# One layer of an audio tower on one core: a row split, low parts, a weight maximum and the last output moved in a hand-written order

## The chip, the core and the metric

The kernel runs on one core of one Trainium2 chip. The metric is the device time of one execution in microseconds. The core has five engines: TensorE (PE, whose weight loads stand as PEld), VectorE (DVE), ScalarE (ACT), GpSimd (POOL) and SyncE (SP, which here only issues transfers). Each engine runs its own list of instructions in order. They wait for each other through semaphores.

## The reference

`x` is 32 sequences of 750 frames with 8 channels. Patches of 16 frames with stride 8 give 92 tokens a sequence, of 128 features. All is float32.

```python
h = patches(x) @ tok_W + tok_b                        # (32, 92, 128)
# attention part, on layernorm(h)
n   = layernorm(h); xn = n / max(norm(n)/sqrt(128), 1e-5) * ln_g
act = silu(xn @ uv_w.T + uv_b)                        # u (256), v (256), base (128)
q, k = rope(base * gamma + beta)                      # two rows of gamma and beta
kernel = square(relu((q @ k.T + w_bias[toeplitz]) / sqrt(128)))
h = h + (u * (kernel @ v)) @ o_w.T + o_b + n
# last part, on layernorm(h) = y over all tokens
x_scale = 448 / max|y| ;  w_scale = 448 / max|weight|
h = h + fp8(y * x_scale) @ fp8(weight * w_scale) / (x_scale * w_scale)
```

The scale of the last part needs the largest magnitude over all tokens, so its products can begin only when every group has its second layernorm.

## The kernel before

Features lie on the 128 partitions where a matrix product contracts over them. The 32 sequences are taken in 8 groups of 4 (368 tokens, three tiles of 128, 128 and 112 rows). Most products of the projections are done in three passes: a high part of each operand in a rounded format (`fp32r`) and a low part that is the difference to the full value. `rawh`/`rawl` are these parts of the projection weights `wuv`, used by group 0; `wuvh`/`wuvl` those of the centred weights, used by the others; `xnTh`/`xnTl` those of the transposed normalised tokens.

Every engine has its order written out by hand, step by step. In step k, for group k: the scores (L382), the bias sum on DVE (`scores_with_bias`), relu and square on ACT, the value products kernel x v (L535, two halves of features), the gates on DVE (`gate(g, 0)` and `gate(g, 1)`), and the output product (L566). In the same step group k+1 has its projections and its rotation (`rotate`, `rotate_rest` on DVE after the cosine and sine products `pcos` and `psin` on POOL), group k+2 is normalised and transposed, group k+3 gets its tokens (L450) and first statistics, and group k-1 its second layernorm. Only the order in which each list was written sets what runs first; there is no planner.

What the change touches, with the lines of the profile:

- Start. `row_in` brings `rowf`, a row of all biases. DVE's `split_row` (L927, L928) splits it in high and low parts, into `row2`: first the token bias, then 384 more elements behind `rows_ready`. `first_statistics`, `first_means`, `first_variances` (L1114 to L1129) give POOL its input `powin`; POOL answers with a power (L870, L871, L877); `gains` (L1101) and `offsets` (L983) prepare the normalisation. `ropes_of_beta` (L945, L946) prepares `tq` and `tk`. POOL computes `rawl` (L826) and `centring` (L874). PE's `centre` makes the centred weights, and DVE's `low_weights` (L938) their low parts.
- Steps. `low_bits` (L1135) makes `xnTl`; the second half of the value products waits for it, since both use `kv_ps[1]`. `WEIGHT_STEP` is the step in which the maximum of the last weight is taken: `weight_maximum` (L951) on DVE, `spread` (L362) on PE, `weight_largest` (L955) on DVE. `weight_scale`, `scale_weight` (L965, L966) and `quantise_weight` (L971 to L973) follow later.
- End. `last_steps` on DVE for group 7: the last join, statistics, gates by tile (`gate_last_tile`, L998), joins by tile (`join_tile`, L1075). On PE `output_by_tile` (L415).

## Time and profile before

| what | value |
|---|---|
| median of 3 runs | 99.1 us (99.01 to 99.25) |
| profiled execution, own time | 99.56 us |
| its span | 97.7 us |
| PE busy | 87.3 us (89%) |
| PE weight loads busy | 79.0 us (81%) |
| DVE busy | 80.7 us (83%) |
| ACT busy | 64.8 us (66%) |
| POOL busy | 55.1 us (56%) |
| mean granted TensorE clock, share of full | 0.996 |
| from 18 to 61 us: PE, DVE, ACT, POOL busy | 42.73, 37.07, 33.45, 30.29 us |

The span is what the trace covers; the execution's own time is 1.86 us longer. A busy share is an average over stages, so it does not tell which engine is late in a given stage. For that one reads the rows in order of time, and in them what stands in square brackets: how long the engine was idle before the row and what released it.

### The profile page before, as it was taken

What the parts mean: (1) busy time and instruction counts of PE and PEld (TensorE: products, weight loads), DVE (VectorE), ACT (ScalarE), POOL (GpSimd) and SP (SyncE); (2) the same over time, 40 slices, a digit from 0 to 9 for tenths busy, and PEclk for the clock granted to TensorE, in tenths of its full rate; (3) what the DMA queues carried; (4) which work ended last, traced back from release to release, by engine and by line L of the source; (5) the groups of instructions that cost most, each with busy time, mean ns of one, the idle gap of its engine ahead of it and who ended that gap; (6) DMA issues with size and microseconds to landing.
All of it is one profiled execution on the core that took longest, in us unless ns stands there. A gap on an engine that the chain in (4) does not pass through costs nothing. (4 is left out here: it accounts for less than half of the span.)

```text
span 97.7 us, 2074 instructions
## 1 busy us (share of the span) xinstructions
PE 87.3 (89%) x653; PEld 79.0 (81%) x653; DVE 80.7 (83%) x278; ACT 64.8 (66%) x154; POOL 55.1 (56%) x63
## 2 busy tenths in 40 slices
PE   5962999889999999999999999899989899949970
PEld 1552799789989999999999999899889886628850
DVE  5599899599898699799889789688879989699940
ACT  2715777894994798499399758966735125797640
POOL 1498549219179949938975994895739354000000
PEclk9999999999999999999999999999999999999998
DMA  1990000032033015004201100300000000001695
GB/s 40 334 281 6 0 0 0 10 85 69 0 77 78 3 26 133 2 0 87 74 0 40 44 0 0 84 0 0 0 0 0 0 7 3 0 0 34 177 256 151
DMA packets 6476, 5.13 MB, mean 53 GB/s; under 512 B 833, under 2 KB 6337, under 8 KB 6466
## 3 DMA queue, kind: packets, MB, share of 16 engines
q1 hardware_dynamic: 6048, 4.81, 18.3%
q10 hardware_dynamic: 418, 0.20, 0.8%
q8 instruction: 5, 0.08, 0.3%
q14 instruction: 5, 0.04, 0.2%
HBM read 2.37 MB, written 1.51 MB: 40 GB/s over the span
## 5 line engine op out<-in xcount | busy, mean ns | idle before, releaser
L535 PE MATMUL bank<-kern,vv 92*128 92x92 f32 x128 | 15.8, 275 | 0.2
L535 PEld LDWEIGHTS bank<-kern,vv 92*128 92x128 f32 x128 | 15.1, 192 | 0.6 <-issue 0.4
L860 POOL TENSOR_SCALAR yn<-h,mv,rr 128x128 f32<-128x128 f32 x18 | 14.6, 821 | 1.0 <-POOL rr L850 1.0
L832 POOL TENSOR_TENSOR pcos<-base,con 128x368 f32<-128x368 f32 x8 | 7.8, 975 | 11.8 <-ACT base L635 11.7
L635 ACT ACTIVATE uT<-bank 128x368 f32<-128x368 f32 x14 | 6.3, 475 | 9.3 <-PE bank L343 7.3
L566 PE MATMUL bank<-wo,prod 128*128 128x128 f32 x84 | 10.5, 275 | 0.0
L850 POOL TENSOR_TENSOR rr<-powin,expo 128x3 f32<-128x3 f32 x8 | 7.2, 899 | 5.8 <-DVE powin L1048 5.7
L877 POOL TENSOR_TENSOR rr<-powin,expo 128x6 f32<-128x6 f32 x7 | 9.9, 1421 | 0.7 <-DVE powin L1129 0.7
L566 PEld LDWEIGHTS bank<-wo,prod 128*128 128x128 f32 x84 | 10.3, 191 | 0.0
L841 POOL TENSOR_TENSOR psin<-bswp,con 128x368 f32<-128x368 f32 x8 | 8.3, 1040 | 3.0 <-DMA bswp<-base 2.3
L990 DVE SCALAR_TENSOR_TENSOR prod<-bank,uT 128x368 f32<-128x368 f32 x15 | 8.0, 536 | 2.0 <-ACT vv L635 1.0
L635 ACT ACTIVATE vv<-bank 92x512 f32<-92x512 f32 x16 | 8.6, 590 | 0.0
L341 PE MATMUL bank<-wuvh,xnTh 128*92 128x256 f32 x28 | 8.4, 301 | 0.0
L450 PE MATMUL bank<-wtok,xT 128*128 128x128 f32 x48 | 7.5, 296 | 1.0 <-DMA xT<-patches 0.8
L341 PE MATMUL bank<-xnTh,wuvh 128*128 128x368 f32 x21 | 8.1, 386 | 0.3 <-ACT uT L635 0.3
L450 PEld LDWEIGHTS bank<-wtok,xT 128*128 128x128 f32 x48 | 6.5, 204 | 2.1 <-DMA wtok<-tok_w 1.1
L596 PE MATMUL bank<-wout,yq 128*128 128x128 f32 x48 | 6.6, 283 | 1.7 <-DVE yq L1274 1.6
L596 PEld LDWEIGHTS bank<-wout,yq 128*128 128x128 f32 x48 | 5.7, 191 | 2.9 <-ACT wout L800 1.9
L342 PE MATMUL bank<-wuvh,xnTl 128*92 128x256 f32 x28 | 7.9, 281 | 0.0
L343 PE MATMUL bank<-wuvl,xnTh 128*92 128x256 f32 x28 | 7.8, 280 | 0.0
L678 ACT ACTIVATE bank<-bank,nm,ra 128x128 f32<-128x128 f32 x21 | 7.8, 437 | 0.0
L1014 DVE SCALAR_TENSOR_TENSOR qT<-psin,col,qT 128x368 f32<-128x368 f32 x8 | 4.8, 597 | 3.1 <-POOL psin L841 3.1
(154 smaller groups left out, 240.6 us busy)
## 6 DMA issues: line engine op xcount, KB each, us to landing
xT<-patches SPq DMA_DIRECT2D x8, 184.0 KB, 3.2
bswp<-base SPq DMA_DIRECT2D x12, 92.0 KB, 2.2
out<-h SPq DMA_DIRECT2D x7, 128.0 KB, 1.9
wuv<-uv_t SPq DMA_DIRECT2D x1, 320.0 KB, 3.2
out<-h SPq DMA_DIRECT2D x1, 224.0 KB, 2.7
out<-h SPq DMA_DIRECT2D x2, 112.0 KB, 2.4
con<-consts SPq DMA_DIRECT2D x1, 156.0 KB, 3.7
wo<-o_t SPq DMA_DIRECT2D x1, 128.0 KB, 3.1
```

Source lines behind the costliest of these rows:

```text
L341: mm(to, w[0], x[0], start=first, stop=False)
L342: mm(to, w[1], x[0], start=False, stop=False)
L343: return mm(to, w[0], x[1], start=False, stop=last)
L450: mm(ps[:, j * D:(j + 1) * D], xT[g.n % 4][:, t0:t0 + 128], wtok[:, :], start=(j == 0), stop=False)
L535: last = mm(per_batch(kv_ps[c], b), vv[g.par][:, b, c * 128:(c + 1) * 128], per_batch(kern[g.par], b), start=True, stop=True)
L566: last = mm(ps[:, j * D:(j + 1) * D], prod[g.par][:, c, t0:t0 + 128], wo[:, c, :], start=False, stop=(j == NT - 1 and c == 1), skip_group_ ...
L596: return mm(bank_[:, lo:lo + D], yq[q][:, t0:t0 + 128], wout[:, :], start=False, stop=stop)
L635: run(to, src, ACT.Silu, **kw).then_inc(silu_done, 1)
L841: nc.gpsimd.tensor_tensor(by_seq(psin[g.par][:, :]), by_seq(bswp[g.par][:, :]), every_seq(con[:, K_SIN:K_SIN + S]), ALU.mult).then_inc(p_r ...
L860: last = nc.gpsimd.tensor_scalar(yn[g.par][:, j, :], h2[:, (g.n * NT + j) * D:(g.n * NT + j + 1) * D], mv2[g.par][:, j, 0:1], rr2[g.par][: ...
L877: nc.gpsimd.tensor_tensor(rr1[g.par][:, :], powin1[g.par][:, :], expo[:, :], ALU.pow).then_inc(pow1_ready, 1)
L990: v.scalar_tensor_tensor(prod[g.par][:, c, :], kv_ps[c][:, 0:T], 1.0 / D, uT[g.par][:, c, :], ALU.mult, ALU.mult).then_inc(prod_ready, 1)
```

## The change

It moves work between places of the same lists and adds almost nothing. At the start, the second row split has 256 elements instead of 384 (the output bias row is left out, as the kernel adds that bias elsewhere) and stands behind the first statistics of group 0. The high and low parts of the raw weights are made in two pieces: 128 columns first, the other 512 later, on POOL behind the power of group 1. The centring matrix comes ahead of the second power of group 0. The second rope of beta moves behind the low weights. In the steps, `low_bits` stands ahead of the first means. The weight maximum moves from step 2 to step 4, its spread and its reading from step 2 to step 5, `scale_weight` from the last steps to step 6. At the end, each tile's two output products are issued together and the first gate of group 7 stands ahead of the second statistics of group 6.

```diff
-        WEIGHT_STEP = 2
+        WEIGHT_STEP = LOOP_TO
+        RAW_PARTS = ((2 * E, 2 * E + D), (0, 2 * E))
...
# PE, scores()
-                    if g.n == WEIGHT_STEP + 1:
-                        pe.wait_ge(wmax_read, 1)
# PE, output_by_tile()
                 for j in range(NT):
                     part(j, 0)
-                for j in range(NT):
                     pe.wait_ge(gate_tile, j + 1)
                     part(j, 1).then_inc(o_tile_ready, 1)
# PE, step(): values of group k + 1, transposes of k + 2
                     if g.first():
                         pe.wait_ge(rows_ready, 1)
-                        pe.wait_ge(wuvl_ready, 1)
+                        pe.wait_ge(rawl_ready, 2)
...
                         if half == 1:
+                            if k.n == WEIGHT_STEP:
+                                pe.wait_ge(wmax_part, 1)
+                                pe.wait_ge(sum_ready, k.n + 1)
+                                spread(kv_ps[0], wmag).then_inc(wmax_all, 1)
                             transpose_tokens(k + 2)
...
                     pe.wait_ge(uv_in, 16)
-                    pe.wait_ge(rows_ready, 1)
...
                     transpose_tokens(g)
+                    pe.wait_ge(rows_ready, 1)
                     centre(1)
...
                     wait(pe, kern_ready, g.n + 1)
+                    if g.n == WEIGHT_STEP:
+                        pe.wait_ge(wmax_read, 1)
...
-                if k.n == WEIGHT_STEP:
-                    pe.wait_ge(wmax_part, 1)
-                    pe.wait_ge(prod_ready, 2 * k.n + 1)
-                    spread(kv_ps[0], wmag).then_inc(wmax_all, 1)
# ACT
-            run(rawh[:, :], wuv[:, :], ACT.Copy).then_inc(rawh_ready, 1)
+            for lo, hi in RAW_PARTS:
+                run(rawh[:, lo:hi], wuv[:, lo:hi], ACT.Copy).then_inc(rawh_ready, 1)
# POOL
-            nc.gpsimd.tensor_tensor(rawl[:, :], wuv[:, :], rawh[:, :].bitcast(F32), ALU.subtract).then_inc(rawl_ready, 1)
+            def low_raw(i):
+                lo, hi = RAW_PARTS[i]
+                pool.wait_ge(rawh_ready, i + 1)
+                nc.gpsimd.tensor_tensor(rawl[:, lo:hi], wuv[:, lo:hi], rawh[:, lo:hi].bitcast(F32),
+                                        ALU.subtract).then_inc(rawl_ready, 1)
+
+            low_raw(0)
...
# POOL, first_powers(): the second power of group 0 now behind centring
                         nc.gpsimd.tensor_tensor(rr1[g.par][:, :], powin1[g.par][:, :], expo[:, :], ALU.pow).then_inc(pow1_ready, 1)
+                        if g.n == 1:
+                            low_raw(1)
# DVE
-            split_row(R_B + D, R_UB).then_inc(rows_ready, 1)
...
                 first_variances(g)
-                ropes_of_beta()
+                split_row(R_VB, R_UB).then_inc(rows_ready, 1)
+                rope_of_beta(0)
                 gains(g)
...
                 low_weights(2)
+                rope_of_beta(1)
                 rotate(g, 0)
...
# DVE, step(): (k + 1).last()
                     rotate(k + 1, 1)
+                    scale_weight()
                     rotate_rest(k + 1)
...
# DVE, step()
                 rotate(k + 1, 0)
+                if k.n == WEIGHT_STEP:
+                    weight_largest()
+                low_bits(k + 2)
                 first_means(k + 3)
                 first_variances(k + 3)
-                low_bits(k + 2)
-                if k.n == WEIGHT_STEP:
+                if k.n == WEIGHT_STEP - 1:
                     weight_maximum()
                 gate(k, 0)
-                if isinstance(k.n, int) and k.n == LOOP_TO:
+                if k.n == WEIGHT_STEP:
                     weight_scale()
                 rotate(k + 1, 1)
                 gate(k, 1)
-                if k.n == WEIGHT_STEP:
-                    weight_largest()
# DVE, last_steps()
                 scores_with_bias(k)
-                scale_weight()
                 quantise_weight()
                 join(k + -1)
+                gate(k, 0)
                 second_statistics(k + -1)
-                gate(k, 0)
```

POOL at the start, before (`rawl` the low part of the raw weights, `rr` the powers' results, `pcos` and `psin` the cosine and sine products of group 0):

```order
L826 TENSOR_TENSOR rawl<-wuv,rawh 128x640
L870 TENSOR_TENSOR rr<-powin,expo 128x3
L871 TENSOR_TENSOR rr<-powin,expo 128x3
L874 TENSOR_SCALAR centring<-con,col 128x128
L877 TENSOR_TENSOR rr<-powin,expo 128x6
L832 TENSOR_TENSOR pcos<-base,con 128x368
L841 TENSOR_TENSOR psin<-bswp,con 128x368
```

Nothing stands between the power of group 1 (128x6) and the cosine product. POOL at the same place, after:

```order
L829 TENSOR_TENSOR rawl<-wuv,rawh 128x128
L876 TENSOR_TENSOR rr<-powin,expo 128x3
L879 TENSOR_SCALAR centring<-con,col 128x128
L881 TENSOR_TENSOR rr<-powin,expo 128x3
L883 TENSOR_TENSOR rr<-powin,expo 128x6
L829 TENSOR_TENSOR rawl<-wuv,rawh 128x512
L838 TENSOR_TENSOR pcos<-base,con 128x368
L847 TENSOR_TENSOR psin<-bswp,con 128x368
```

A piece of 512 columns now stands between the power of group 1 and the cosine product of group 0, and the centring matrix has moved ahead of a power.

DVE in step 6, before (the rotations of group 7, then the means of group 5):

```order
L1006 SCALAR_TENSOR_TENSOR qT<-pcos,col,tq 128x368
L1006 SCALAR_TENSOR_TENSOR kT<-pcos,col,tk 128x368
L1014 SCALAR_TENSOR_TENSOR qT<-psin,col,qT 128x368
L1014 SCALAR_TENSOR_TENSOR kT<-psin,col,kT 128x368
L1041 BN_AGGR mv<-bn 128x2 x3
```

The four rotation rows follow each other. DVE in step 6, after (`wrnd` and `wexp` belong to the weight of the last part):

```order
L1014 SCALAR_TENSOR_TENSOR qT<-pcos,col,tq 128x368
L1014 SCALAR_TENSOR_TENSOR kT<-pcos,col,tk 128x368
L973 TENSOR_SCALAR wrnd<-wffn,wmag 128x128
L974 TENSOR_SCALAR wexp<-wrnd 128x128
L1022 SCALAR_TENSOR_TENSOR qT<-psin,col,qT 128x368
L1022 SCALAR_TENSOR_TENSOR kT<-psin,col,kT 128x368
L1049 BN_AGGR mv<-bn 128x2 x3
```

The two scaling rows stand between the rotations by cosine and those by sine.

DVE in the last stretch, before (`ssum` the bias sum of group 7, `wq` the quantised weight, `h` the join of group 6, `prod` the gates of group 7):

```order
L1093 TENSOR_TENSOR ssum<-bank,biasT 92x368
L965 TENSOR_SCALAR wrnd<-wffn,wmag 128x128
L966 TENSOR_SCALAR wexp<-wrnd 128x128
L971 TENSOR_SCALAR wrnd<-wexp 128x128
L972 TENSOR_TENSOR wrnd<-wrnd 128x128
L973 TENSOR_TENSOR wq<-wrnd 128x128
L1025 TENSOR_TENSOR h<-bank,obias 128x384
L1033 BN_STATS bn<-h 128x6 x3
L990 SCALAR_TENSOR_TENSOR prod<-bank,uT 128x368
L998 SCALAR_TENSOR_TENSOR prod<-bank,uT 128x128 x2
```

Five weight rows stand ahead of the join. The same stretch, after:

```order
L1101 TENSOR_TENSOR ssum<-bank,biasT 92x368
L979 TENSOR_SCALAR wrnd<-wexp 128x128
L980 TENSOR_TENSOR wrnd<-wrnd 128x128
L981 TENSOR_TENSOR wq<-wrnd 128x128
L1033 TENSOR_TENSOR h<-bank,obias 128x384
L998 SCALAR_TENSOR_TENSOR prod<-bank,uT 128x368
L1041 BN_STATS bn<-h 128x6 x3
L1006 SCALAR_TENSOR_TENSOR prod<-bank,uT 128x128 x2
```

Three weight rows are left there, and the gate has passed the statistics.

## Rows read from the trace of the kernel before

**Rows 1.** The chain that ended last, first and last piece: start us, us, what.

```profile
85.02 0.32 DVE coarse L1263
...
94.57 0.29 DVE h L1299
```

**Rows 2.** The timeline of the start: start us, us, engine line op out<-in xcount [idle before <-releaser].

```profile
4.58 1.24 DVE L928 TENSOR_TENSOR row<-rowf,row 1x384 fp32r<-1x384 f32 x1
...
4.87 0.42 PE L455 MATMUL bank<-row,ones 128*128 128x384 f32 x1
...
5.48 1.74 POOL L826 TENSOR_TENSOR rawl<-wuv,rawh 128x640 fp32r<-128x640 f32 x1
...
5.86 0.29 DVE L1114 BATCH_NORM_STATS2 bn<-bank 128x6 f32<-128x128 f32 x1
...
7.39 0.89 POOL L870 TENSOR_TENSOR rr<-powin,expo 128x3 f32<-128x3 f32 x1 [0.17 <-DVE powin L1129]
...
7.52 0.32 DVE L946 SCALAR_TENSOR_TENSOR tq<-con,col,tq 128x92 f32<-128x92 f32 x1
...
8.53 0.23 DVE L1101 TENSOR_SCALAR rxg<-rr,col 128x3 f32<-128x3 f32 x1
```

**Rows 3.** The timeline of the start, group 1's power to group 2's transposes.

```profile
10.26 1.32 POOL L877 TENSOR_TENSOR rr<-powin,expo 128x6 f32<-128x6 f32 x1 [0.68 <-DVE powin L1129]
...
11.81 0.16 DVE L983 SCALAR_TENSOR_TENSOR nm<-mv,rr 128x6 f32<-128x6 f32 x1
...
13.53 0.97 POOL L832 TENSOR_TENSOR pcos<-base,con 128x368 f32<-128x368 f32 x1 [1.95 <-ACT base L635]
...
13.64 0.89 DVE L1128 TENSOR_SCALAR powin<-mv 128x3 f32<-128x3 f32 x1
...
14.46 0.98 POOL L841 TENSOR_TENSOR psin<-bswp,con 128x368 f32<-128x368 f32 x1
...
14.84 1.00 DVE L1006 SCALAR_TENSOR_TENSOR qT<-pcos,col,tq 128x368 f32<-128x368 f32 x1
...
17.24 0.59 DVE L1014 SCALAR_TENSOR_TENSOR kT<-psin,col,kT 128x368 f32<-128x368 f32 x1
...
18.18 0.81 PE L382 MATMUL bank<-qT,kT 128*92 128x92 f32 x8
...
19.96 0.55 PE L465 MATMUL bank<-con,xn 128*128 128x128 f32 x3 [0.25 <-ACT xn L725]
```

**Rows 4.** The timeline of steps 0 to 3: value products, spread, a rotation.

```profile
22.66 0.92 DVE L1006 SCALAR_TENSOR_TENSOR kT<-pcos,col,tk 128x368 f32<-128x368 f32 x1
...
29.20 2.16 PE L535 MATMUL bank<-kern,vv 92*128 92x92 f32 x16
...
30.23 0.97 PEld L535 LDWEIGHTS bank<-kern,vv 92*128 92x128 f32 x8 [0.16 <-DVE xnTl L1135]
...
37.73 2.11 PE L535 MATMUL bank<-kern,vv 92*128 92x92 f32 x16
...
40.72 0.39 PE L362 MATMUL bank<-con,wmag 128*128 128x128 f32 x2
...
46.38 1.92 PE L535 MATMUL bank<-kern,vv 92*128 92x92 f32 x16
```

**Rows 5.** The timeline of step 6 and the last bias sum's successor.

```profile
69.99 1.44 POOL L841 TENSOR_TENSOR psin<-bswp,con 128x368 f32<-128x368 f32 x1 [0.68 <-ACT bswp L710]
...
71.47 0.60 DVE L1014 SCALAR_TENSOR_TENSOR qT<-psin,col,qT 128x368 f32<-128x368 f32 x1 [0.86 <-POOL psin L841]
...
72.73 0.86 PE L382 MATMUL bank<-qT,kT 128*92 128x92 f32 x8 [0.28 <-DVE kT L1014]
...
74.28 0.37 DVE L965 TENSOR_SCALAR wrnd<-wffn,wmag 128x128 f32<-128x128 f32 x1
```

**Rows 6.** The timeline of the end: last value products, first join by tile.

```profile
75.80 1.92 PE L535 MATMUL bank<-kern,vv 92*128 92x92 f32 x16
...
79.28 0.52 DVE L1075 TENSOR_TENSOR h<-bank,h 128x128 f32<-128x128 f32 x2 [0.38 <-PE bank L415]
```

More of the change, by code:

```diff
@@ L823, in _ @@
             pool.wait_ge(uvrow_ready, 1)
-            pool.wait_ge(rawh_ready, 1)
-            nc.gpsimd.tensor_tensor(rawl[:, :], wuv[:, :], rawh[:, :].bitcast(F32), ALU.subtract).then_inc(rawl_ready, 1)
+            def low_raw(i):
[4 more added lines that the diff above has]
+            low_raw(0)
             def cosines(g):
@@ L870, in first_powers @@
                         nc.gpsimd.tensor_tensor(rr1[g.par][:, NT:], powin1[g.par][:, NT:], expo[:, NT:], ALU.pow).then_inc(pow0_ready, 1)
-                        nc.gpsimd.tensor_tensor(rr1[g.par][:, 0:NT], powin1[g.par][:, 0:NT], expo[:, 0:NT], ALU.pow).then_inc(pow1_ready, 1)
                         pool.wait_ge(con_in, 16)
@@ L875, in first_powers @@
                                                 ALU.add, ALU.mult).then_inc(centring_ready, 1)
+                        nc.gpsimd.tensor_tensor(rr1[g.par][:, 0:NT], powin1[g.par][:, 0:NT], expo[:, 0:NT], ALU.pow).then_inc(pow1_ready, 1)
                     else:
                         nc.gpsimd.tensor_tensor(rr1[g.par][:, :], powin1[g.par][:, :], expo[:, :], ALU.pow).then_inc(pow1_ready, 1)
+                        if g.n == 1:
+                            low_raw(1)
             def step(k):
@@ L939, in low_weights, with rope_of_beta @@
                                 ALU.subtract).then_inc(wuvl_ready, 1)
-            def ropes_of_beta():
+            def rope_of_beta(c):
+                dve.wait_ge(con_in, 16)
                 dve.wait_ge(col_in, 16)
-                for t, b, bs in ((tq, C_BQ, C_BQS), (tk, C_BK, C_BKS)):
-                    link(v.tensor_scalar(t[:, :], con[:, K_COS:K_COS + S], col[:, b:b + 1], None, ALU.mult))
-                    link(v.scalar_tensor_tensor(t[:, :], con[:, K_SIN:K_SIN + S], col[:, bs:bs + 1], t[:, :],
-                                                ALU.mult, ALU.add))
+                t, b, bs = ((tq, C_BQ, C_BQS), (tk, C_BK, C_BKS))[c]
+                link(v.tensor_scalar(t[:, :], con[:, K_COS:K_COS + S], col[:, b:b + 1], None, ALU.mult))
+                link(v.scalar_tensor_tensor(t[:, :], con[:, K_SIN:K_SIN + S], col[:, bs:bs + 1], t[:, :],
+                                            ALU.mult, ALU.add))
             def weight_maximum():
```

## Prediction

> **What bounds the kernel now.** I read three views: the page's busy shares, the chain that ended last, and the rows in order of time. The page shows TensorE (PE) busiest, at 89% of the span, and the reader is to see that the other engines are well below. The chain starts only at 85.02 us, behind the last maximum, and ends at 94.86 us [rows 1]. The change touches nothing there, so the question is how much earlier or later that tail starts. Times that stand here without a group are from the same timeline; they show slack, and no term is read from one of them alone. The work splits into a start (to the first scores, 18.18 us), seven steps, and an end. I call group 0's round "step 0". In a clean step PE bounds: step 3 has no PE idle and its value products take 1.92 us [rows 4]. I look for places where PE waited, and ask what waits there afterwards.
>
> **The start.** Before, VectorE (DVE) splits 384 row elements ahead of the first statistics. That subtraction lies from 4.58 to 5.82 us, and the statistics start at 5.86 us, although the tokens were ready at 5.29 us [rows 2]. Now they can start at 5.38 us. Three statistics, three means and two small rows took 1.37 us from 5.86 to 7.23; one stretched row among them (0.32 us beside GpSimd's 1.74 us subtraction [rows 2]; the median of its kind is 0.21) becomes short, so DVE is through at 6.60. Behind it come the shorter split (a cast and a subtraction of 256 elements, 0.31 + 0.39 us, between the 128 and the 384 case) and one rope of beta (0.64 us instead of 1.30). The gains start at 7.94 instead of 8.53 us. GpSimd no longer stands in the way: its first low part is 128 columns (0.35 us at 2.72 ns per column, 1.74/640), so the first power runs 6.76 to 7.65. The centring matrix comes at 8.03 instead of 9.57. The first normalisation, its transposes and the base product then all lie 0.6 us earlier.
>
> This does not last. The 512 columns left over cost GpSimd 512 x 2.72 = 1.39 us, and they now stand behind the power of group 1. That power ends at 11.58 - 0.6 = 10.98 [rows 3], so the subtraction runs 11.05 to 12.44. The values of group 0 need it at 13.13 - 0.6 = 12.53 us: just in time. But DVE's next small row (offsets of group 1, two SBUF inputs) starts 0.23 us after that power, inside the subtraction. What happens to a DVE row on SBUF data while GpSimd runs a tensor-tensor row is shown twice [rows 3] and once in step 0 [rows 4]: a 3-element row took 0.89 us, and rotations 1.00 and 0.92 where 0.59 is the median of the eight. The two of rows 3 were freed about 0.8 us after a GpSimd row of 0.97 us had begun, that is 0.15 before its end. So the offsets would be freed at 12.29 instead of 11.22: 1.07 us lost. Behind them on DVE stand the normalisation of group 1 (12.5 to 13.5; its transposes want it at 13.37, so PE waits 0.28), the two other low weights, the second rope of beta (0.64 us, moved here) and the rotations. The 3-element variance row again meets the sine product and is freed at 14.70. The chain low weights 14.85, rope 15.18, two rotations 15.82, low bits 16.82, two rest rotations 17.3 and 17.8 ends at 18.37; before, the keys ended at 17.83 [rows 3]. The first scores then start at 18.52 instead of 18.18. PE's next wait hides most of that: before, the transposes of group 2 sat idle until ScalarE's normalisation at 19.96 [rows 3]. That comes from the base product of group 1, at 17.6 before and after, so they start at 20.0, and I book **+0.1 us**. If nothing stalled, keys would be ready at 17.8, the base product at 17.0, and the transposes at 19.4: -0.56. Ends: -0.56 and +0.4; I take +0.1, since the nearest rows are those three stalls.
>
> The Trainium skill ("SBUF — State Buffer", Who interferes with whom) says that a DVE instruction with two SBUF inputs, or in a two-port mode, contends with a GpSimd instruction that reads SBUF, and that the loser blocks for the whole instruction. The rows agree for tensor-tensor rows, but free DVE 0.15 us before GpSimd's end; by the rule's wording this term would be 0.15 us worse and the sum -0.09. They disagree for the power (rival 4).
>
> **Steps 1 and 2.** The low bits now stand ahead of the means. In step 1 the value products took 2.16 us instead of 1.92, since their second half waited for the low bits at 30.23; in step 2 they took 2.11 us [rows 4]. The low bits move ahead by the means and the variances (29.11 to 29.64, 0.5 us), limited by ScalarE's high part (29.32), so both waits go: 0.24 + 0.19. In step 1 I count only 0.20, as DVE's gate comes 0.1 later and the keys had 0.34 us to spare. The spread of the weight maximum leaves step 2: two PE passes, 40.72 to 40.95 in the stream, 0.23 us [rows 4], and with them DVE's 0.61 us wait. Together **-0.62 us** (ends -0.70 and -0.35, if another wait takes over in step 1).
>
> The maximum itself goes to step 4, 0.27 us before a gate that waits 0.47 us for PE; the low bits now wait 0.04 us for their high part and the rest shifts behind, so the gate is 0.07 late: nothing, ends 0 and +0.1. The spread goes to step 5, where PE idles 0.32 us until 61.45 for ScalarE; it can start once the sum is written at 61.07: hidden, at worst +0.23 [rows 4]. Its reader on DVE comes at 62.0 in front of low bits that had 0.69 us of idle; the value products that now wait for it started at 62.55.
>
> **Step 6.** Two rows of weight scaling (the first 0.37 us, both 0.76 from start to next start) move from behind the last scores to ahead of the rest rotations of group 7. DVE idles 0.86 us there [rows 5], so by the clock they fit. But it idles for the sine product, a GpSimd tensor-tensor row, and that row had itself taken 1.44 us because DVE's key rotation kept it out until 70.53. Both scaling rows read and write SBUF. Either the first one keeps the port and the product ends 0.3 later, or the product goes first, frees DVE at 71.28, and both rows follow. The rest rotations start near 71.86 instead of 71.47. The scores of group 7 waited for exactly these keys (72.73, idle 0.28) and nothing on PE is free to fill in, and behind them PE runs without a gap to the last value products at 75.80. I book **+0.38 us** (ends 0 and +0.5).
>
> **The end.** Count from the start P of the last value products (75.80 before). Before, DVE joined at P+0.40, since the five weight rows ran until 76.2. Now it joins at P+0.25, as o_ready comes from PE. The gate of half 0 follows at P+1.14, as in the other steps, the statistics end at P+2.18, and the last tiles' gates run to P+2.75 (before P+2.59). The powers' input is 0.17 later but GpSimd has room. The first tile can be joined at P+3.17 instead of P+3.48 [rows 6]. The gain does not hold: PE now issues each tile's two products together, four passes or 0.5 us apart, so tile 2 comes at P+4.02, and DVE's third join at P+4.02 instead of 4.12. **-0.1 us** (ends -0.3 and +0.15).
>
> **The sum.** +0.1 - 0.62 + 0.38 - 0.1 = -0.24 us. The profiled execution took 99.56 us (span 97.7), 0.46 above the median of 99.1. The difference carries over: 99.32 for such an execution, and 98.86 for the median, say 98.85.
>
> **Rivals.**
> 1. *The start keeps its gain.* The offsets of group 1 are six elements a partition; if they slip past the 512-column subtraction, the start gives -0.56 and the sum is -0.90: 98.2; if the scaling rows also slip in, -1.28: 97.8. For it: ScalarE, PE and GpSimd really are 0.6 us ahead at 11 us. Against it: the stalled rows of 3 elements. Chance 0.22.
> 2. *Slower: the step-0 variances fall into the sine product.* The low bits of group 2 moved ahead, so the variances of group 3 start near 22.1 to 22.3, and the sine product starts at 22.22 with its swap. One row a tenth of a microsecond late is held until 23.0; the gate, the keys (already held once: 0.92 us [rows 4]) and the second gate stand behind it, the keys end 0.7 later, and they had 0.64 us. It decides from a shift of 0.1 us. Price: step 0 +0.2 to +0.4, and with a start at its bad end of +0.4 the sum is -0.24 + 0.3 + 0.3 = +0.36: 99.45. Chance 0.15.
> 3. *The change does nothing:* steps 1 and 2 are refilled by the ScalarE wait of 0.24 us ahead of step 1's transposes and by POOL's sine product, giving -0.35 there, sum 0.03: 99.1. Chance 0.10.
> 4. *The power locks too.* The shortened row split and the rope would wait for the first power (to 7.65), and all DVE rows of the start come 0.35 us later, sum +0.11: 99.2. Against it: the rope's second row, with two SBUF inputs, ran in its 0.32 us in the middle of that power [rows 2]. Chance 0.05. This is what the wording of the Trainium skill gives (same page and section).
>
> **Numbers.** The forecast has 0.48. About 0.2 us (0.2%) is what a measurement can tell from no change. My own case spreads by 0.25 us around 98.85: faster 0.27, same 0.18, slower 0.03 of its 0.48. Rival 1 is faster; rival 2 slower; rivals 3 and 4 are mostly the same. Faster 0.51, same 0.29, slower 0.20. Range 98.1 to 99.4.
>
> **What would show it.** Right: the first normalisation on ScalarE near 8.4 us; the group-1 offsets a full microsecond behind the power; scores of group 0 near 18.4; value products at 1.92 us in steps 1 and 2; a step from the scores of group 2 to those of group 3 that is as long as the one after it; the rest rotations of group 7 more than 0.9 us behind the end of the key rotation; PE idle before scores 7 grown to 0.6. Wrong: offsets right behind the power, a sine product ending 0.9 us after the key rotation with scaling already done, or PE waits of over 0.2 us that are new in steps 1 to 5.

## The result, and the profile after

The changed kernel took 99.66 us (median of 5 runs, 99.44 to 99.98) where the kernel before took 99.10 (98.96 to 99.31) beside it. The ratio is 1.0048, with an interval of 1.0025 to 1.0071. It is slower; the forecast was 98.85 us and faster, with a range up to 99.4. Run again (12 runs against 35) the same changed kernel gave 1.0024 [1.0003, 1.0046]. The two medians put the loss at 0.24 and 0.48% (about 0.2 to 0.6 us); the two intervals together reach from 0.03 to 0.7%. Ratios leave out executions more than 1.5% above the fastest of their kernel, nearly all of which had a mean granted clock of about 0.98 (12 of the 145 of the kernel before that were timed beside the experiments, none of 17 of the changed kernel, which can be chance).

The odd thing is that the changed kernel's profiled execution agrees with the forecast nearly row by row. The start, in the timeline (start us, us, engine line op out<-in, and in brackets the idle time before and what ended it):

```profile
5.33 0.69 DVE L1122 BATCH_NORM_STATS2 bn<-bank 128x6 f32<-128x128 f32 x3 [1.21 <-PE bank L453]
...
7.96 0.23 DVE L1109 TENSOR_SCALAR rxg<-rr,col 128x3 f32<-128x3 f32 x1
...
9.71 0.52 PE L463 MATMUL bank<-con,xn 128*128 128x128 f32 x3 [0.97 <-ACT xn L726]
...
10.98 1.27 POOL L829 TENSOR_TENSOR rawl<-wuv,rawh 128x512 fp32r<-128x512 f32 x1
...
11.24 1.04 DVE L991 SCALAR_TENSOR_TENSOR nm<-mv,rr 128x6 f32<-128x6 f32 x1
...
13.95 0.95 DVE L1136 TENSOR_SCALAR powin<-mv 128x3 f32<-128x3 f32 x1
...
15.34 0.94 PE L448 MATMUL bank<-wtok,xT 128*128 128x128 f32 x6 [0.38 <-DVE wuvl L945]
...
17.84 0.59 DVE L1022 SCALAR_TENSOR_TENSOR kT<-psin,col,kT 128x368 f32<-128x368 f32 x1
...
18.13 0.33 PE L344 MATMUL bank<-xnTl,wuvh 128*128 128x368 f32 x1
...
18.49 0.89 PE L381 MATMUL bank<-qT,kT 128*92 128x92 f32 x8
...
20.08 0.55 PE L463 MATMUL bank<-con,xn 128*128 128x128 f32 x3
```

The first gains came at 7.96 (forecast 7.94, before 8.53 [rows 2]). The offsets of group 1 took 1.04 us behind GpSimd's 512 columns, where they had taken 0.16 [rows 3]. The first scores came at 18.49 (forecast 18.52), behind the keys (17.84 + 0.59 = 18.43). Then the steps and the end:

```profile
29.46 1.92 PE L539 MATMUL bank<-kern,vv 92*128 92x92 f32 x16
...
37.71 1.92 PE L539 MATMUL bank<-kern,vv 92*128 92x92 f32 x16
...
60.77 0.46 PE L363 MATMUL bank<-con,wmag 128*128 128x128 f32 x2
...
69.65 1.48 POOL L847 TENSOR_TENSOR psin<-bswp,con 128x368 f32<-128x368 f32 x1 [0.68 <-ACT bswp L711]
...
70.19 1.03 DVE L973 TENSOR_SCALAR wrnd<-wffn,wmag 128x128 f32<-128x128 f32 x1
...
71.39 0.60 DVE L1022 SCALAR_TENSOR_TENSOR qT<-psin,col,qT 128x368 f32<-128x368 f32 x1
...
72.65 0.86 PE L381 MATMUL bank<-qT,kT 128*92 128x92 f32 x8 [0.54 <-DVE kT L1022]
...
78.88 0.68 DVE L1083 TENSOR_TENSOR h<-bank,h 128x128 f32<-128x128 f32 x2
```

The value products of steps 1 and 2 are down to 1.92 us (2.16 and 2.11 [rows 4]). The scaling row stands beside the sine product and takes 1.03 us, and the last scores wait 0.54 instead of 0.28 [rows 5]. The first tile is joined at 78.88 instead of 79.28 [rows 6]. The chain of waits has the same tail as in [rows 1], 0.20 us earlier at both ends:

```profile
84.82 0.32 DVE coarse L1273
...
94.37 0.29 DVE h L1309
```

So this one pair of traces says -0.20 us at the last copy (forecast: -0.24), and the timed runs say +0.2 to +0.6. Even of the -0.20 only -0.03 is left in the two executions' own times, 99.53 against 99.56 us: what follows the last copy took 5.16 us in one and 4.99 in the other. One trace on either side is not enough here. I therefore read the same marks in every trace taken, and that gave an account in three parts.

### The profile page after: what moved, and what is told of

It reads as the page before. It is cut to its first block and busy times, and to the rows that moved or that the text cites. A ratio compares the mean times of both kernels' runs of the same rounds, so it can differ in the third digit from the quotient of the medians.

```text
span 97.7 us, 2080 instructions
## 1 busy us (share of the span) xinstructions
PE 87.7 (90%) x653; PEld 78.9 (81%) x653; DVE 80.6 (83%) x278; ACT 64.5 (66%) x155; POOL 54.5 (56%) x64
## 5 line engine op out<-in xcount | busy, mean ns | idle before, releaser
L381 PE MATMUL bank<-qT,kT 128*92 128x92 f32 x64 | 6.7, 247 | 0.6 <-DVE kT L1022 0.5
```

## The account in three parts

The marks are three rows: PE's first transposes of group 0 (10.29 before), the first scores (18.18), and the last copy (94.57). Part A runs to the transposes, B from there to the scores, C from the scores to the last copy. All values are us, worked out as differences of these rows' starts.

| kernel | A | B | C |
|---|---|---|---|
| before, first trace | 10.29 | 7.89 | 76.39 |
| before, second trace | 10.24 | 7.90 | 76.11 |
| changed, first trace | 9.71 | 8.78 | 75.88 |
| changed, second trace | 10.15 | 8.77 | 75.83 |
| start part alone | 10.28 | 8.83 | 76.07 |
| start without the raw weights' split | 10.16 | 8.25 | 76.32 |
| same, both ropes in their old place | 10.84 | 7.88 | 76.10 |
| rope and centring matrix moved only | 10.10, 10.18 | 8.24, 8.26 | 76.05, 76.32 |
| scaling alone | 10.33 | 7.89 | 76.26 |
| changed without the start part | 9.98 | 7.90 | 75.87 |
| same, scaling in its old place | 10.19 | 7.90 | 75.68 |
| same, with the moved rope | 10.23 | 8.24 | 75.64 |
| changed without the raw weights' split | 10.18 | 8.26 | 75.85 |
| before, one filling matmul | 10.14 | 7.90 | 76.08 |
| changed, one filling matmul | 10.13 | 8.77 | 75.83 |
| changed, more filling matmuls | 10.03 | 8.78 | 75.83 |

In these seventeen traces B follows the kernel's text to a few hundredths, and so does C, but for two values 0.27 apart. B costs 0.35 us for the rope behind the low weights (8.25 against 7.90, raw weights whole) and 0.53 more for the raw weights' split (8.78 against 8.25). A changes from execution to execution.

The 0.35 and the 0.53 are read one on top of the other; the raw weights' split with both ropes in their old place was not run. The rows above say that it would cost more than 0.53 by itself. Behind the held offsets the low weights are late too, PE's tokens of group 3 wait 0.38 us for the last of them (15.34), and PE's last product ahead of the scores starts at 18.13. In the kernel before, the scores follow that product 0.16 us behind (18.02, 18.18). So without the moved rope they could start at about 18.30, an estimate, and B would be 8.59 instead of 7.90.

The account ends at the start of the last copy. From there to the end of the execution's own time it is 4.90 to 5.23 us in these seventeen traces, with no order by kernel. So one trace's total can differ by 0.3 us from another's without any part of the account.

Three traces are left out, in which PE took longer further on, so B isn't fixed in every execution. Low bits and weight step alone had the longer matmuls until past 10 us (A 10.34, B 8.23 with the old start, C 75.77). The other two, the end alone and before with more filling matmuls, ran at a mean granted clock of 0.979 and 0.983 (B 9.28 and 9.38). In the account I use the timed runs only for these two.

## Experiments

Ratios are against the kernel before, run on the same chip beside each; 5 rounds each.

**The parts, each alone.** First the kernel before against itself, as a measure of what a run can tell.

> The kernel before, unchanged, for a second trace of it. Theory A (the trace that the prediction was read from is unrepresentative: its execution took 99.56 us, 0.46 above the median, and the loss lay in places that the sum counted as gains, the stall of step 1 and the long value products of step 2): this trace has a span near 97.2 us and value products of 1.92 us in step 1 or 2. Theory B (the trace is typical and the change behaves differently from execution to execution): span again 97.6 to 97.7, value products of 2.16 and 2.11 us in steps 1 and 2. Ratio 1.000 in both.

Measured: 0.9998 [0.9984, 1.0012].

The start part alone (the diff shown under the change, its hunks of `RAW_PARTS`, `rows_ready`, `low_raw`, `centring`, `rope_of_beta` and the two split rows):

> Only the start of the change: row split behind the first statistics, raw weights in two pieces, centring matrix ahead of a power, second rope of beta behind the low weights. The prediction's term is +0.1 us on the start of group 2's transposes, with the offsets of group 1 held until about 12.2 us. Theory A: the start costs +0.1 to +0.3 us. Theory B (the variable part sits in the new start, where GpSimd and VectorE meet): median +0.4 us or more, and its runs spread wider than those of the kernel before.

Measured: 1.0063 [1.0043, 1.0083]. This part is slower, and by more than the whole change. The low parts ahead of the means with the weight step:

```diff
-        WEIGHT_STEP = 2
+        WEIGHT_STEP = LOOP_TO
...
# DVE, step(); the spread, its reading and their waits move as in the diff of the change
+                low_bits(k + 2)
                 first_means(k + 3)
                 first_variances(k + 3)
-                low_bits(k + 2)
```

> Only the steps: low bits ahead of the means, the weight maximum in step 4 and its spread and reading in step 5. The prediction's term is -0.62 us. Theory A: much less, -0.1 to -0.3, since the stalls are not in a typical execution; the spread's 0.23 us should remain. Theory B: -0.5 to -0.7.

Measured: 1.0006 [0.9978, 1.0035], no verdict by the ratio. By the account its C is 75.77, against 76.11: -0.34 us. The timed runs don't show that much. Two of the executions in that ratio had a mean granted clock of 0.983 (100.35 and 100.39 us); the medians without them give 0.998. So a gain is likely, but smaller than the account's. In the trace itself it was used up by the longer matmuls of its start (last copy at 94.34, in the second trace of before at 94.25). The scaling rows alone (`scale_weight()` between `rotate` and `rotate_rest` of step 6):

> Only the two scaling rows moved to step 6, ahead of the rest rotations of group 7. The prediction's term is +0.38 us. Both theories: +0.2 to +0.4 against the kernel before, with the keys of group 7 and their scores later by that; less if the freed 0.76 us on VectorE in the last steps lets the join of group 6 start earlier.

Measured: 1.0016 [1.0003, 1.0029], slower, C +0.15. The end alone (each tile's two output products together, gate ahead of the statistics):

> Only the end of the change: each tile's two output products together, and the first gate of group 7 ahead of the statistics of group 6. The prediction's term is -0.1 us. If the four parts add up, the measured whole (+0.48), start (+0.62), steps (about -0.1) and scaling (+0.15) leave -0.2 for it. Rival: DVE's weight rows stay where they were here, so the join of group 6 is late and the gate ahead of the statistics makes them late: 0 to +0.2.

Measured: 0.9991 [0.9970, 1.0011], no difference shown.

**The whole change again, and without its start.**

> The whole change once more, for a second trace and more times. Theory C, formed on the traces so far: TensorE starts slow in some executions (the three-tile token row sum of L453 takes 0.67 us instead of 0.42 until about 10 us) and the new start depends on it, the old one does not. With a slow start the trace should have its scores of group 0 at 19.0 to 19.2 us instead of 18.49 and a span of 98.0 to 98.2; with a fast one 18.5 and 97.7. Theory A: scores at 18.5 in any execution, span 97.7, and the median near 99.5 to 99.7 either way. Ratio 1.004 to 1.005.

Measured: 1.0024 [1.0003, 1.0046]. Its profiled execution has a different start. The timeline:

```profile
5.06 0.67 PE L453 MATMUL bank<-row,ones 128*128 128x384 f32 x1
...
5.76 0.69 DVE L1122 BATCH_NORM_STATS2 bn<-bank 128x6 f32<-128x128 f32 x3 [1.49 <-PE bank L453]
...
8.39 0.23 DVE L1109 TENSOR_SCALAR rxg<-rr,col 128x3 f32<-128x3 f32 x1
...
10.15 0.52 PE L463 MATMUL bank<-con,xn 128*128 128x128 f32 x3 [0.97 <-ACT xn L726]
...
18.92 0.89 PE L381 MATMUL bank<-qT,kT 128*92 128x92 f32 x8
```

The same product of 384 columns takes 0.67 us instead of 0.42 [rows 2], and the first statistics get their tokens only at 5.76. The old split in front of them ended at 5.82, so there is next to nothing to win here: the first gains come 0.14 us earlier than before (8.39 against 8.53), not 0.57.

> The whole change without its start part. If start alone carries the loss: 99.33 - 0.1 to -0.3, ratio 0.997 to 0.999. If the parts do not add (theory B): about +0.2 or more, ratio over 1.002.

Measured: 0.9967 [0.9944, 0.9989], faster than both kernels. The start part is the loss.

**What in the start part costs.** First without the split of the raw weights (`low_raw` and `RAW_PARTS` left as before):

> The start part without the split of the raw weights: row split behind the first statistics, centring ahead of a power, second rope behind the low weights; the low part of all 640 columns is made in one piece as before. Theory: the 512-column piece that holds VectorE's offsets of group 1 for 1.0 us is what costs; without it the offsets stand 0.15 to 0.25 us behind the power, and the start is at 0 to -0.3 against the kernel before. Rival: the slow TensorE start costs by itself, since the first statistics wait for the tokens (5.88 instead of 5.33): then +0.3 to +0.6 as well.

Measured: 1.0027 [1.0008, 1.0045], where the whole start part has 1.0063: somewhat less than half of its loss is left. Its timeline shows where B still loses:

```profile
11.68 0.15 DVE L983 SCALAR_TENSOR_TENSOR nm<-mv,rr 128x6 f32<-128x6 f32 x1
...
14.72 0.67 DVE L945 TENSOR_SCALAR tk<-con,col 128x92 f32<-128x92 f32 x1
...
18.41 0.81 PE L382 MATMUL bank<-qT,kT 128*92 128x92 f32 x7 [0.20 <-DVE kT L1014]
```

The offsets are back at 0.15 us. The rope, moved behind the low weights, now meets the sine product (its first row takes 0.67 us), and the scores wait for the keys. Then the ropes back in their old place as well:

```diff
-                rope_of_beta(0)          # and rope_of_beta(1) behind low_weights(2)
+                ropes_of_beta()
```

> Of the start part only the split of the value bias row behind the first variances and the means' power behind the centring matrix; both ropes of beta stay in front of the first gains as before, and the raw weights are split whole. Theory R (the second rope's 0.64 us behind the low weights delays the first keys; that is what is left of the loss when the raw weights aren't split, 1.0027): this kernel loses that, 0.998 to 1.000, and scores of step 0 no longer wait for kT of VectorE. Theory C (TensorE's slow first matmuls make the first statistics wait for the tokens, and nothing is gained by taking the row split away from in front of them, while the split behind them costs its time): 1.001 to 1.003, with the first statistics at 5.75 or later.

Measured: 1.0093 [1.0056, 1.0131], outside of what either theory gave. One of the six executions ran at a mean granted clock of 0.983 (101.02 us); the medians without it give 1.007, which is also outside. B is back at 7.88, but A is 10.84:

```profile
7.01 0.27 DVE L927 CAST row<-rowf 1x256 fp32r<-1x256 f32 x1
...
7.32 0.41 DVE L928 TENSOR_TENSOR row<-rowf,row 1x256 fp32r<-1x256 f32 x1
...
9.08 0.23 DVE L1100 TENSOR_SCALAR rxg<-rr,col 128x3 f32<-128x3 f32 x1
...
10.84 0.52 PE L465 MATMUL bank<-con,xn 128*128 128x128 f32 x3 [0.98 <-ACT xn L725]
```

The moved split, 0.76 us with its gaps, now stands between the variances and the gains, where nothing hides it. In front of the statistics most of it had filled a wait for the tokens. In the change only the rope's leaving makes up for it. The other corner of this square, the split in front and the rope moved, was run twice:

> Of the start part only the second rope of beta behind the low weights and the means' power behind the centring matrix; the split of 384 row elements stays ahead of the first statistics and the raw weights are split whole. Theory S (the moved split is the loss: 0.68 us of VectorE now stand between the first variances and the first gains, where it took 0.1 to 0.5 us in front of the statistics; the rope's move gives back about 0.6%, 1.0093 against 1.0027): the first gains come at 8.3 us, when GpSimd's first power ends, scores of step 0 at 17.9 to 18.3, ratio 0.996 to 0.999. Rival (the gain of the rope is only that it unblocks the late split; with the split in front its 0.64 us return in full behind the low weights, where its first row waits for the sine product too, 0.67 instead of 0.27): 1.000 to 1.003, scores of step 0 at 18.4.

Measured: 1.0047 [1.0023, 1.0071]. The gains came at 8.31 us as theory S said, but the scores at 18.34, as its rival said, and the ratio is above both. Here the gains waited 0.58 us for POOL's first power, so A is only 0.06 to 0.19 shorter, and B loses its 0.35.

> The same kernel as front_late_rope once more. If its profiled execution was the odd one, the new profile shows where its timed executions lose 0.5 us: the account would then have a part that changes (from the transposes to the scores above 8.24 us, or a step of 8.7 us where 8.47 stood), and the ratio is again near 1.0047. Rival: the median of the first round was the odd one, and the ratio comes at 1.000 to 1.003 with the same profile.

Measured: 1.0008 [0.9988, 1.0028], inside what the rival gave. But the profile is not the same, as the first theory had said: C is 76.32 instead of 76.05, with a step of 8.71 us where 8.47 stood. The faster trace belongs to the round with the slower ratio, so the traces don't explain the ratios here, and which of the two rounds is the odd one isn't settled. The two own times (99.39 and 99.84 us) differ by 0.45, of which the account gives 0.37 (A 0.08, B 0.02, C 0.27). Why the two ratios differ by 0.4% stays open, since the timed executions leave no rows.

**Does TensorE's speed at the start decide?** More filling matmuls between the token groups, in both kernels, to make PE's early stretch denser:

```diff
-FILL = (5, 2, 1)
+FILL = (6, 2, 1)
+                    if g.n == 1:
+                        keep_clock(kv_ps[1], 2)      # ahead of tokens(1)
+                    keep_clock(kv_ps[1], 2)          # behind tokens(2)
```

> The changed kernel with one more filling matmul before the first tokens and two more behind each of the first two token groups, so that TensorE is busy from about 2 to 8 us. Theory C (the start part loses because TensorE's early matmuls run slow in many executions, 1.65 us for six token passes instead of 0.94, until 7 to 11 us; more early work brings the higher speed forward): first statistics at 5.35 to 5.5, scores of step 0 at about 18.5, 0.3 to 0.5 us under the changed kernel, ratio 0.998 to 1.000. Rival (the filling work lies in front of the tokens and only delays them, and the speed comes when it comes): 1.002 to 1.006.

Measured: 1.0047 [1.0034, 1.0061]; its first row of 384 columns still took 0.67 us.

> The kernel before with the same filling matmuls. Theory C: the old start hides most of the slow tokens behind the split of the 384-wide row, so it gains little, 0.998 to 1.000, with scores of step 0 at 17.9 to 18.2. Rival (the filling work delays the tokens): 1.001 to 1.004.

Measured: 1.0011 [0.9995, 1.0028]. The filling bought nothing. Then the opposite, `FILL = (1, 2, 1)`:

> The kernel before with one filling matmul ahead of the tokens instead of five. Theory C: the first matmuls now run slow in every execution (128x384 row 0.67 us, six passes 1.65), but the first statistics start at 5.8 to 5.9 as before, since the split of 384 elements ends then anyway; 0.999 to 1.002. Rival: PE's slow stretch lasts so long that centring and base products of step 0 run slow as well (past 11 us): 1.004 or more.

Measured: 0.9997 [0.9975, 1.0020]. The timeline of this kernel:

```profile
5.07 0.67 PE L455 MATMUL bank<-row,ones 128*128 128x384 f32 x1
...
5.77 0.69 DVE L1114 BATCH_NORM_STATS2 bn<-bank 128x6 f32<-128x128 f32 x3
...
8.38 0.23 DVE L1101 TENSOR_SCALAR rxg<-rr,col 128x3 f32<-128x3 f32 x1
```

The old start hides the longer matmuls fully: its gains come no later than in the first trace.

> The changed kernel with one filling matmul ahead of the tokens instead of five. Theory C: all executions are slow ones, first statistics at 5.75 to 5.9 and never at 5.33, gains at 8.4 to 8.5; the loss against before_cold is 0.2 us larger than that of the changed kernel against before: 1.005 to 1.008. Rival (b: the losses further on decide, whatever TensorE does at the start): as the changed kernel, 1.002 to 1.005, and the same distance to before_cold as between changed and before.

Measured: 1.0026 [1.0005, 1.0046], with statistics at 5.74 and A 10.13. So long early matmuls alone don't make the changed kernel slower than it is anyway. The rows came within 0.03 us of what theory C said, the ratio as its rival said. The two don't exclude each other if the early matmuls are long in most executions of the changed kernel anyway, which is what the traces look like: of all 20, the row took 0.66 or 0.67 us in twelve, 0.54 in two, and 0.42 in six. How often it is so in the timed runs isn't known.

**The gainful parts, and the whole without the raw split.**

> Left out of the change: the start part and the move of the scaling of the weight rows; left in: low parts ahead of the means, the weight-step move, the last output tile by tile with the gate ahead of the statistics. Theory A (each part acts by itself and the ratios add: start +0.6%, scaling +0.16%, steps about -0.2%, end -0.1%): this kernel is at 0.995, 0.16% under the change without the start part (0.9967), some 98.95 us, and in its profile psin of step 7 is at about 1.44 us with the rest of qT started about 0.2 us earlier after it. Rival (the scaling rows only change place, their cost is the same 1.2 us of VectorE on either side of the join): 0.9967 again, within 0.1%.

Measured: 0.9979 [0.9953, 1.0006]. C is 75.68, 0.19 under that with the scaling in step 6, as theory A said; the ratio can't tell it (0.9979 here, 0.9967 with it, and the intervals overlap).

> The low parts ahead of the means, the weight-step move, the last output tile by tile with the gate ahead of the statistics, and of the start only the second rope behind the low weights and the centring matrix ahead of the means' power. Theory S: 0.2% under the same kernel without the moved rope (0.9979, in undisturbed executions 0.997), so 0.994 to 0.996. Rival: the rope returns in full before the keys, 0.998 to 1.000.

Measured: 0.9978 [0.9943, 1.0013], the same as without the moved rope. In the two traces the rope costs 0.38 us up to the first scores (A + B 18.47 against 18.09) and 0.34 at the last copy; intervals as wide as these can't show that. Two of its executions ran at a mean granted clock of 0.983; the medians without them give 0.997, between theory S (0.996 at most) and its rival (0.998 at least).

> The whole change, but the raw weights are split in one piece of 640 columns as before. The account by three parts: transposes of group 0 at 10.1 (or 9.7 where TensorE's first matmuls run fast), 8.25 us from there to the first scores instead of 8.77, 75.83 from there to the last copy; so 0.53 us under the changed kernel (1.0024 and 1.0048): 0.997 to 0.9995. Rival (the port's stall of the offsets is absorbed in the medians, as TensorE waits elsewhere): as the changed kernel, 1.001 to 1.004.

Measured: 0.9982 [0.9967, 0.9996], inside what the account gave, outside what its rival gave. This is the clearest single step: the change without the split of the raw weights is faster than before, with it slower. In this trace PE's first matmuls were short, and the statistics did come early:

```profile
5.30 0.69 DVE L1113 BATCH_NORM_STATS2 bn<-bank 128x6 f32<-128x128 f32 x3 [1.10 <-PE bank L452]
...
5.46 1.54 POOL L825 TENSOR_TENSOR rawl<-wuv,rawh 128x640 fp32r<-128x640 f32 x1 [0.19 <-ACT rawh L625]
...
6.02 0.31 DVE L1120 BATCH_NORM_AGGREGATE mv<-bn 128x2 f32<-128x6 f32 x3
...
6.37 0.66 DVE L1127 TENSOR_SCALAR powin<-mv 128x3 f32<-128x3 f32 x1
```

But then the first variance row is held to the end of POOL's whole split (5.46 + 1.54 = 7.00), and the gain of the early statistics is gone in another way. So the split in two pieces does buy A 0.47 us in such an execution (9.71 against 10.18); it pays 0.52 for it in B, in each of the four traces of the changed kernel and its variants with filling.

## Why the prediction was wrong, step by step

- **The gains 0.6 us earlier** (start). The step that failed first. It took the tokens' readiness at 5.29 us, read from one trace, for a property of the kernel. In the five traces with the whole new start the transposes stand 4.38 to 4.40 us behind the first statistics, and these start when PE has the tokens: 5.33 us where the row of 384 columns took 0.42, 5.64 to 5.88 where it took 0.67. With the old split in front, twelve traces have the statistics at 5.55 to 5.92 with either duration. So in most traces A gains 0.1 us (10.24 to 10.15) instead of 0.5.
- **The stall of the offsets and the rope behind the low weights.** Right in mechanism and nearly in size: B was forecast at 8.83 (18.52 - 9.69) and is 8.78 and 8.77. Inside it the stall was put too high, at 1.07 us, and measured 0.89 (1.04 against 0.15), as GpSimd's piece took 1.27 us and not 1.39. This did not reach the scores, since the variances behind it wait for the sine product anyway (they end at 13.95 + 0.95 = 14.90).
- **"PE's next wait hides most of that", +0.1.** The wait hides nothing. The transposes of group 2 did come only 0.12 later in the first trace (20.08; 20.51 in the second), but the next scores are set by the first ones: in the pair, scores of group 0 are +0.31 and of group 1 +0.28 (25.98 against 25.70). In all twenty traces the scores of group 1 start 7.48 to 7.52 us behind those of group 0, which start anywhere from 17.88 to 19.65. And C does not get shorter where A + B is late: it is 75.88 and 75.83 in the two traces of the changed kernel, whose first scores are 0.43 us apart. So the start costs +0.31 us in the pair, and -0.09 + 0.87 = +0.78 between the two second traces. The forecast had booked +0.1.
- **Steps 1 and 2, -0.62.** Right against the trace that it was read from (-0.25 in step 1, -0.48 in step 2, +0.10 later in step 5, where the spread was to cost nothing), but half of step 2 was that trace's own. Against the second trace of before, the part alone gives -0.34.
- **Scaling, +0.38.** The mechanism was right (held beside the sine product); it measured +0.27 in the pair, +0.15 and +0.19 in the experiments.
- **End, -0.1.** -0.12 in the pair, -0.09 by C (75.68 against 75.77).
- **The sum in the pair.** That -0.20 came so near to the forecast's -0.24 is in part luck: the start was 0.21 worse than booked, the scaling 0.11 better, and the other terms differed by 0.06 in all.
- **The difference carries over to the median.** This sentence is the fault behind the others. Against the second trace of before, the changed kernel's second trace sums to -0.09 + 0.87 - 0.28 = +0.50 us and its first to -0.53 + 0.88 - 0.23 = +0.12. The two timed ratios, +0.24% and +0.48%, lie in that span.

Of the rivals, none is the one that came. Rival 2 (slower through step 0's variances) had the sign and named 99.45; but its mechanism did not come: the variance rows of step 0 took their 0.17 us ahead of the sine product in both traces (22.30 and 22.73 against 22.55 and 23.22). Rival 4 is refuted: the split of the row ran in its 0.42 us inside the first power. Rival 1's condition, that the offsets slip past, was met by no trace (1.00 to 1.04 us in the five with the split in two pieces). Rival 3 put steps 1 and 2 at -0.35, and against the second trace of before they are at -0.34. That agreement is luck: the changed kernel's steps had not refilled (8.45 and 8.24 us, in sum -0.73 in the pair), but the second trace of before had a shorter step 2 and step 5 gave 0.10 back.

Why step 2 differed between two executions of the kernel before can be seen. GpSimd's three normalising rows and DVE's key rotation meet in step 1. The first trace, and then the second:

```profile
29.20 2.78 POOL L860 TENSOR_SCALAR yn<-h,mv,rr 128x128 f32<-128x128 f32 x3 [0.18 <-POOL rr L850]
...
30.80 0.59 DVE L1006 SCALAR_TENSOR_TENSOR kT<-pcos,col,tk 128x368 f32<-128x368 f32 x1
...
31.94 0.97 POOL L841 TENSOR_TENSOR psin<-bswp,con 128x368 f32<-128x368 f32 x1
```

```profile
29.13 2.36 POOL L860 TENSOR_SCALAR yn<-h,mv,rr 128x128 f32<-128x128 f32 x3 [0.18 <-POOL rr L850]
...
30.73 0.79 DVE L1006 SCALAR_TENSOR_TENSOR kT<-pcos,col,tk 128x368 f32<-128x368 f32 x1
...
31.45 0.99 POOL L841 TENSOR_TENSOR psin<-bswp,con 128x368 f32<-128x368 f32 x1
```

In the first DVE was in first and POOL's last row was held 0.42 us; in the second POOL was in first and DVE lost 0.2. That one of them held the other is read from these durations; no run moved either row by itself. The sine product then starts 6.24 or 5.79 us after the scores of group 1 (25.70 and 25.66), and C is 76.39 or 76.11. Of the eleven traces with the old order in the steps, four have the long form and seven the short one.

## What to carry to other kernels

Before you sum up a change from a trace, take a second trace of the same kernel, and give each wait that you remove the shorter of its two values. Work that fills a wait for the start-up (tokens, weights, transfers) is free where it stands, and moving it behind the wait makes it cost its full time. In this kernel a long GpSimd tensor-tensor row is best left where VectorE reads PSUM or waits anyway; splitting it in two makes two places where it can hold VectorE.

## What the runs showed of the hardware that I had not expected

- PE's first matmuls take either 0.42 or 0.67 us (in two traces 0.54) for the same 128x384 row. The granted clock doesn't show it. This is the stretch from 3.5 to 9.5 us of the changed kernel's second trace, with its 0.67 us rows (span of the stretch, busy time of PE, PEld, DVE, ACT and POOL, granted clock, transfer share, GB/s):

```profile
3.50:9.50 6.00, 5.18 (x24) 4.43 (x24) 4.02 (x21) 2.69 (x9) 3.62 (x5) 1.00 0.61 186
```

  When the shorter time begins differs by microseconds between executions. In the trace of the low bits and weight step alone the transposes of group 0 took 0.86 us instead of 0.52, again with a granted clock of 1.00. They took 0.87 in the trace of the end alone, and there the granted clock fell, behind a wait of 1.85 us of PE for the centring matrix, to 0.50 from 11 to 13 us, the lower of its two levels (1.2 and 2.4 GHz). A wait of 2.33 us at the same place in the second trace of before brought no fall. Whether the long early rows are the lower level as well isn't shown. More filling matmuls (1.0047) and fewer (1.0026) gave the changed kernel no median outside what it had without (1.0048 and 1.0024). The cause of the two durations stays open.
- DVE is held to GpSimd's very end: the offsets ended at 11.24 + 1.04 = 12.28, POOL's row at 10.98 + 1.27 = 12.25. The Trainium skill ("SBUF — State Buffer", Who interferes with whom) says that the loser blocks for the whole instruction, and here the traces agree to 0.03 us, by where the held row ends. The prediction's 0.15 us comes out if a held row's end less its usual time is taken for its release (14.53 - 0.17 = 14.36, against GpSimd's 14.50). The rows behind a held one follow its end. An aggregation row of 0.31 us (L1120 above) ran through the same GpSimd row unheld, and so did the statistics.
- The old split's subtraction of 384 elements took 1.23 to 1.25 us in all twelve traces that have it, and 0.42 for 256 elements where it was moved. In front of the statistics it lies beside a GpSimd tensor-tensor row, and it ends 0.41 us behind that row's end (4.37 + 1.04 = 5.41, 4.58 + 1.24 = 5.82); that it is held there is an inference from these durations:

```profile
4.37 1.04 POOL L821 TENSOR_TENSOR row<-rowf,row 1x384 fp32r<-1x384 f32 x1 [0.96 <-ACT row L624]
```

- Who gets in first is decided within 0.1 us, and it can move 0.27 us of the end without any change in the kernel.
